# Two stages of a gated cross-attention network: combine in pairs of batches, output product from bf16 halves

### Which function is being tuned?

```python
x = x + tanh(g_xattn[0]) * cross_attention(layernorm(x), ctx, ...)
x = x + tanh(g_ffn[0])   * mixture_of_experts(layernorm(x), ...)
# third sublayer: auto-correlation attention, per batch
q, k, v = layernorm(x) @ Wq + bq, ctx @ Wk + bk, ctx @ Wv + bv
qf, kf = rfft(q over time), rfft(k over time)
c = qf.real * kf.real + 1j * -(qf.imag * kf.imag)
mean_value = mean(irfft(c) over heads and channels)       # one number per delay
weights, delay = top_k(mean_value, 9)
agg = sum_k softmax(weights)[k] * roll(v, -delay[k])
x = x + tanh(g_xattn[1]) * (agg @ Wo + bo)
x = x + tanh(g_ffn[1])   * ternary_ffn(layernorm(x), ...)
```

### What was edited?

In the combine stage VectorE and GpSimd work on pairs of batches: one copy names the rows of two batches, one pair of GpSimd operations makes the deviations of two, one copy keeps two sums. Gathers run eight batches ahead instead of four, `u` and `cf` have four slots, `xfT` two, and the products four PSUM banks. TensorE's order becomes context spectrum, row spectrum, product of the batch before, with the bias row first in the product; a product is reduced three to four batches later. In the stage of delayed values the output product is made from bf16 halves: `wvo` and `aT` are each split into a high and a low part, and the three products high-high, high-low and low-high are summed. ScalarE writes the high part, VectorE the low part; the product follows two batches behind its transform, with four banks for the transforms.

```diff
-    AHEAD = 4
+    AHEAD = 8
...
-    xb, cb, gb = banks[0:2], banks[2:4], banks[4:6]
+    xb, cb, gb = banks[0:2], banks[2:4], banks[4:8]
@@ GpSimd, combine @@
...
-                pool.tensor_scalar(ve[:, :], mv[:, p, 1:2], LN_EPS, 1.0, ALU.add, ALU.mult).then_inc(ves, 1)
+                pool.tensor_scalar(ve[:, :], mv[:, :, 1], LN_EPS, 1.0, ALU.add, ALU.mult).then_inc(ves, 1)
...
-                pool.tensor_tensor(rs[:, p:p + 1], ve[:, :], K.half[:, :], ALU.pow).then_inc(rss, 1)
+                pool.tensor_tensor(rs[:, :], ve[:, :], half2, ALU.pow).then_inc(rss, 1)
             for r in range(AHEAD):
-                gather(r, r)
-            deviation(0, 0)
-            for b, r, h in quads(pool, n):
-                if not last(b, n, 1):
-                    deviation(b + 1, (r + 1) % 2)
+                gather(r, r, r // 2)
+            deviations(0, 0)
+            for b, r, h in octets(pool, n):
+                if r % 2:
+                    continue
+                pr = 4 * h + r // 2
+                if not last(b, n, 2):
+                    deviations(b + 2, pr + 1)
                 if not last(b, n, AHEAD):
-                    gather(b + AHEAD, r)
+                    gather(b + AHEAD, r, pr + AHEAD // 2)
+                    gather(b + AHEAD + 1, r + 1, pr + AHEAD // 2)
@@ TensorE, combine @@
...
-            def product(b, p):
+            def product(b, p, k):
+                if not first(b, 4):
+                    pe.wait_ge(prods, b - 3)
+                pe.matmul(gb[k][:, 0:DX], dc[:, :], brow[:, :], start=True, stop=False)
                 pe.wait_ge(xfs, b + 1)
-                if not first(b, 2):
-                    pe.wait_ge(prods, b - 1)
                 for c in range(DC):
-                    pe.matmul(gb[p][:, 0:DX], xfT[:, c * P:(c + 1) * P], gm[:, c, :], start=c == 0, stop=False)
-                pe.matmul(gb[p][:, 0:DX], dc[:, :], brow[:, :], start=False, stop=True).then_inc(gmm, 1)
...
+            for b, r, h in quads(pe, n):
+                p = r % 2
+                context_spectrum(b, p, 2 * h + r // 2)
+                row_spectrum(b, p)
+                if not first(b, 1):
+                    product(b - 1, 1 - p, (r - 1) % 4)
@@ VectorE, combine @@
...
+                    name_rows(b + AHEAD, r)
+                    update(b + 2, k)
+                    reduce(b - 4, 0, r % 4, pr - 2)
+                    reduce(b - 3, 1, r % 4 + 1, pr - 2)
+                normalise(b, 0, pr)
+                    stats(b + 2, 0)
+                    update(b + 3, k + 1)
+                normalise(b + 1, 1, pr)
+                    stats(b + 3, 1)
+                    aggregate(b + 2, 0)
+                    aggregate(b + 3, 1)
+                    keep_sums(b - 4)
@@ delayed values: weights, TensorE, VectorE @@
...
-    wvo = sb("wvo", [P, DC, D])
+    wvo = sb("wvo", [P, 2, DC, D], BF16)
...
+                dve.tensor_tensor(wvo[:, 1, m, :], banks[1 + m][:, 0:D], wvo[:, 0, m, :], ALU.subtract
+                                  ).then_inc(w_high, 1)
...
-                for c in range(DC):
-                    mm = pe.matmul(ybank[p][:, 0:D], aT[:, p, c * P:(c + 1) * P], wvo[:, c, :],
-                                   start=c == 0, stop=c == DC - 1)
+                k = 0
+                for ap, wp in ((0, 0), (0, 1), (1, 0)):
+                    for c in range(DC):
+                        mm = pe.matmul(ybank[p][:, 0:D], aT[:, r, ap, c * P:(c + 1) * P], wvo[:, wp, c, :],
+                                       start=k == 0, stop=k == 3 * DC - 1)
+                        k += 1
...
-                if not first(b, 1):
-                    out(b - 1, 1 - p)
+                if not first(b, 2):
+                    out(b - 2, (r + 2) % 4)
...
+            def low_part(b, r):
+                dve.wait_ge(aTs, b + 1)
+                if not first(b, 4):
+                    dve.wait_ge(ymm, b - 3)
+                for c in range(DC):
+                    last = c * P - 1 if c else None
+                    cols = slice(c * P, (c + 1) * P)
+                    ins = dve.tensor_tensor(aT[:, r, 1, cols], abank[r][:, (c + 1) * P - 1:last:-1], aT[:, r, 0, cols],
+                                            ALU.subtract)
+                ins.then_inc(aTl, 1)
...
+            for b, r, h in quads(dve, n):
+                low_part(b, r)
+                if not first(b, 2):
+                    residual(b - 2, r % 2)
```

More of the change, by code:

```diff
@@ L1433, in combine_and_correlate @@
     cin = sb("cin", [P, 2, D])
-    u = sb("u", [P, 2, D])
+    u = sb("u", [P, 4, D])
     grow = sb("grow", [P, n])
@@ L1437, in combine_and_correlate @@
     xh = sb("xh", [P, 2, D])
[L1438 to L1442, removed]
-    xb, cb, gb = banks[0:2], banks[2:4], banks[4:6]
+    xfT = sb("xfT", [P, 2, DC * P])
+    cf = sb("cf", [P, 4, DX])
+    prod = sb("prod", [P, 2, DX])
+    pc = sb("pc", [P, 2])
+    st, mv, ve, rs = sb("st", [P, 2, 6]), sb("mv", [P, 2, 2]), sb("ve", [P, 2]), sb("rs", [P, 2])
+    xb, cb, gb = banks[0:2], banks[2:4], banks[4:8]
     ctl = [sem("ctx0"), sem("ctx1")]
@@ L1462, in _, with gather @@
         def _(pool):
-            def gather(b, r):
-                pool.wait_ge(ats, b + 1)
+            half2 = K.half[:, 0:1].broadcast_to([P, 2])
+            def gather(b, r, pr):
+                pool.wait_ge(ats, pr + 1)
                 if not first(b, AHEAD):
@@ L1470, in gather, with deviations, context_spectrum @@
                     in_offset=bass.IndirectOffsetOnAxis(ap=at[:, r:r + 1], axis=0)).then_inc(got[r], 16)
-            def deviation(b, p):
+            def deviations(b, pr):
                 if not first(b, 1):
-                    pool.wait_ge(rss, b)
-                pool.wait_ge(mvs, b + 1)
+                    pool.wait_ge(rss, pr)
+                pool.wait_ge(mvs, b + 2)
                 pool.sem_inc(K.passed, 1)
-                pool.tensor_scalar(ve[:, :], mv[:, p, 1:2], LN_EPS, 1.0, ALU.add, ALU.mult).then_inc(ves, 1)
-                pool.wait_ge(ves, b + 1)
-                if not first(b, 2):
-                    pool.wait_ge(xhs, b - 1)
-                pool.tensor_tensor(rs[:, p:p + 1], ve[:, :], K.half[:, :], ALU.pow).then_inc(rss, 1)
-            for r in range(AHEAD):
-                gather(r, r)
-            deviation(0, 0)
-            for b, r, h in quads(pool, n):
-                if not last(b, n, 1):
-                    deviation(b + 1, (r + 1) % 2)
+                pool.tensor_scalar(ve[:, :], mv[:, :, 1], LN_EPS, 1.0, ALU.add, ALU.mult).then_inc(ves, 1)
+                pool.wait_ge(ves, pr + 1)
+                if not first(b, 1):
+                    pool.wait_ge(xhs, b)
+                pool.tensor_tensor(rs[:, :], ve[:, :], half2, ALU.pow).then_inc(rss, 1)
+            for r in range(AHEAD):
+                gather(r, r, r // 2)
[6 more added lines that the diff above has]
+                    deviations(b + 2, pr + 1)
                 if not last(b, n, AHEAD):
-                    gather(b + AHEAD, r)
+                    gather(b + AHEAD, r, pr + AHEAD // 2)
+                    gather(b + AHEAD + 1, r + 1, pr + AHEAD // 2)
         @block.tensor
         def _(pe):
-            def spectra(b, p, h):
+            def context_spectrum(b, p, h):
                 pe.wait_ge(ctl[p], 16 * h + 16)
@@ L1498, in spectra, with row_spectrum @@
                 pe.matmul(cb[p][:, 0:D], dft[:, :], cin[:, p, :], start=True, stop=True).then_inc(cfmm, 1)
-                if not first(b, 1):
-                    product(b - 1, 1 - p)
+            def row_spectrum(b, p):
                 pe.wait_ge(xhs, b + 1)
@@ L1507, in spectra @@
                 mm.then_inc(xfmm, 1)
-            def product(b, p):
+            def product(b, p, k):
+                if not first(b, 4):
+                    pe.wait_ge(prods, b - 3)
+                pe.matmul(gb[k][:, 0:DX], dc[:, :], brow[:, :], start=True, stop=False)
                 pe.wait_ge(xfs, b + 1)
-                if not first(b, 2):
-                    pe.wait_ge(prods, b - 1)
                 for c in range(DC):
-                    pe.matmul(gb[p][:, 0:DX], xfT[:, c * P:(c + 1) * P], gm[:, c, :], start=c == 0, stop=False)
-                pe.matmul(gb[p][:, 0:DX], dc[:, :], brow[:, :], start=False, stop=True).then_inc(gmm, 1)
-            for b, p, h in steps(pe, n):
-                spectra(b, p, h)
-            product(n - 1, 1)
+                    mm = pe.matmul(gb[k][:, 0:DX], xfT[:, p, c * P:(c + 1) * P], gm[:, c, :], start=False,
+                                   stop=c == DC - 1)
+                mm.then_inc(gmm, 1)
+            for b, r, h in quads(pe, n):
+                p = r % 2
+                context_spectrum(b, p, 2 * h + r // 2)
+                row_spectrum(b, p)
+                if not first(b, 1):
+                    product(b - 1, 1 - p, (r - 1) % 4)
+            product(n - 1, 1, 3)
         @block.scalar
@@ L1525, in weigh @@
                 act.wait_ge(got[r], 16 * h + 16)
-                if not first(b, 2):
```

(158 more changed lines are left out.)

### What did one profiled run look like?

One profiled execution on the slowest core, in us unless ns is written; L12 is line 12 of the kernel. 1 busy time (PEld: TensorE's weight loads), 2 busy tenths in 40 slices (PEclk: granted clock), 3 DMA queues, 4 the chain that ended last, 5 costly groups with the idle time before them and its releaser, 6 DMA issues. The chain is left out here.

```text
span 3429.0 us, 92941 instructions
## 1 busy us (share of the span) xinstructions
PE 3000.6 (88%) x28905; PEld 2101.3 (61%) x29070; DVE 2233.0 (65%) x4836; ACT 1760.1 (51%) x3413; POOL 1124.4 (33%) x2246
## 2 busy tenths in 40 slices
PE   3999999999999420899999999969997988999998
PEld 2777777777777310566666666646664975555554
DVE  3888888888888696222222222237774338999997
ACT  1666666666666255222222222215552338888886
POOL 3233333333333177111011100017775802333333
PEclk7999999999999655999999999979998999999999
DMA  3555555555555132322122221114332653322232
GB/s 97 145 147 150 145 148 143 146 145 144 146 146 142 35 122 100 87 74 68 49 74 70 74 62 50 50 46 107 105 106 80 150 129 81 90 87 86 86 92 62
DMA packets 429021, 348.76 MB, mean 102 GB/s; under 512 B 197459, under 2 KB 404310, under 8 KB 428886
## 3 DMA queue, kind: packets, MB, share of 16 engines
q1 hardware_dynamic: 356342, 244.19, 27.5%
q0 software_dynamic: 16096, 48.25, 4.8%
q10 hardware_dynamic: 56448, 54.54, 4.7%
HBM read 164.73 MB, written 142.77 MB: 90 GB/s over the span
## 5 line engine op out<-in xcount | busy, mean ns | idle before, releaser
L1274 PE MATMUL d_hb<-d_tT,d_w 128*128 128x512 bf16 x1820 | 450.2, 382 | 145.3 <-DMA d_tT<-parts 107.6
L1332 DVE SCALAR_TENSOR_TENSOR d_hT<-d_hb,d_hT 128x512 bf16<-128x512 f32 x320 | 220.9, 692 | 541.8 <-ACT d_hT L1312 541.8
L1312 ACT ACTIVATE d_hT<-d_hb 128x512 bf16<-128x512 f32 x320 | 190.9, 597 | 548.0 <-PE d_hb L1274 547.2
L1286 PE MATMUL d_yb<-d_w,d_hT 128*128 128x256 bf16 x3840 | 460.7, 273 | 0.0
L1286 PEld LDWEIGHTS d_yb<-d_w,d_hT 128*128 128x128 bf16 x3840 | 376.8, 98 | 96.2 <-issue 0.8
L1274 PEld LDWEIGHTS d_hb<-d_tT,d_w 128*128 128x128 bf16 x1920 | 185.5, 98 | 329.2 <-issue 122.2
L786 DVE TENSOR_REDUCE a_negm<-a_s 128x8 f32<-128x1024 f32 x256 | 312.2, 1220 | 93.6 <-PE a_s L531 93.4
L687 ACT ACTIVATE a_pT<-a_st,a_maddT 128x1024 f32<-128x1024 f32 x256 | 285.1, 1114 | 3.0 <-PE a_st L545 1.8
L1896 PE MATMUL h_bank<-h_xT,h_wf 128*128 128x512 bf16 x960 | 251.1, 382 | 27.2 <-DMA h_xT<-parts 17.2
L1908 PE MATMUL h_bank<-h_wp,h_hT 128*128 128x256 bf16 x2048 | 265.1, 273 | 0.7 <-DVE h_hT L2117 0.7
L1908 PEld LDWEIGHTS h_bank<-h_wp,h_hT 128*128 128x128 bf16 x2048 | 200.3, 98 | 78.1 <-DVE h_hT L2117 1.0
(11 more groups left out here) (291 smaller groups left out, 6308.3 us busy)
## 6 DMA issues: line engine op xcount, KB each, us to landing
stacked<-a_stg SPq DMA_DIRECT2D x256, 128.0 KB
a_qst<-stacked SPq DMA_DIRECT2D x128, 192.0 KB
a_kst<-stacked SPq DMA_DIRECT2D x128, 192.0 KB
parts<-a_zeros SPq DMA_DIRECT2D x128, 160.0 KB
eout<-d_ys ACTq DMA_DIRECT2D x40, 512.0 KB
xres<-x SPq DMA_DIRECT2D x128, 128.0 KB, 2.8
a_cin<-ctx SPq DMA_DIRECT2D x128, 128.0 KB, 2.7
stacked<-a_stg ACTq DMA_DIRECT2D x128, 128.0 KB
```

The source lines that it names most:

```text
L1274: mm = pe.matmul(bank[:, 0:G], w1[:, ep, wp, c * FF + f * P:c * FF + (f + 1) * P], tT[:, p, tp, c, :], start=k == 0, stop=k == 5)
L1286: mm = pe.matmul(yb[s][:, 0:D], hT[:, f % RING, hp, s * P:(s + 1) * P], w2[:, ep, wp, f * D:(f + 1) * D], start=f == 0 and hp == 0 and wp ...
L1312: act.activation(hT[:, f % RING, 0, :], hb[f % 2][:, 0:G], ACT.Relu).then_inc(hh, 1)
L1332: dve.scalar_tensor_tensor(hT[:, f % RING, 1, :], hb[f % 2][:, 0:G], 0.0, hT[:, f % RING, 0, :], ALU.max, ALU.subtract).then_inc(hl, 1)
```

### What were the times without the change?

| | |
|---|---|
| time, median of 3 runs (lowest to highest) | 3427.88 us (3427.45 to 3435.11) |
| profiled execution: its own time / its span | 3430.59 us / 3429.0 us |
| TensorE matmul / weight load busy | 3000.6 / 2101.3 us |
| VectorE / ScalarE / GpSimd busy | 2233.0 / 1760.1 / 1124.4 us |
| granted TensorE clock, mean | 0.943 |

### What was expected?

Combine was taken as bound by VectorE and TensorE about level, delayed values by TensorE's streaming: 3428 - 59 (combine) + 6 (filling, draining) - 23 (bf16 halves) + 1 (splitting weights) = 3353 us, within 3330 to 3382.

### Faster or slower?

The kernel now needs 1.4% less time.

The changed kernel takes 3378.4 us (median of 4 runs, 3377.03 to 3385.85); before it was 3428.78 us in the runs beside it. The ratio is 0.9856, with a 95% interval of 0.9844 to 0.9868: 50 us, or 1.4%, faster. The profiled execution took 3377.03 us and has a span of 3375.4 us. The forecast was 3353 us within 3330 to 3382.

The account below looks back on a forecast made before the run.

Parts of the forecast that it names:

- The new order hides the wait for xfT: Combine stage: the row spectrum between xfT and its product hides the 0.44 us that the product's weight load waits.
- VectorE's work shrinks a little, and GpSimd has room: Combine stage: VectorE's 1.89 us per batch shrinks a little, two small copies serving pairs; SyncE, ScalarE and GpSimd have room.
- A period of 2.0 us, since TensorE needs 1.86: Combine stage: TensorE needs 1.86 us per batch, VectorE about level; 2.0 us instead of 2.46 saves 59 us.
- Filling and draining cost about 6 us: Combine stage: eight gathers of 0.99 us before the first deviation instead of four, and four reductions at the end.
- bf16 halves save 23 us, the split costs 1: Delayed values: six bf16 matmuls take 0.68 us instead of 0.86, saving 23 us; splitting the weights adds about 1 us.
- the share of busy transfers: Delayed values: transfers were expected to grow from 62% to about 72% busy.

### Why was the prediction right about the gain and wrong about its size?

The kernel became 50 us faster, 3378.4 us against a forecast of 3353 and near the upper end of the stated 3330 to 3382. The main cause is the combine stage, 328.4 to 293.4 us, and there it is two things that work only together: TensorE's new order, with the product behind the next row spectrum, and the work in pairs with its later reduction. With the old order put back and all else as changed, the stage took 341 us. With the new order and the later reduction but single batches, it took 328 us, with four and with eight gathers ahead.

1. *The new order hides the wait for xfT, ScalarE's copy of the row spectrum.* This held. In the old order row spectrum, ScalarE's copy, product and bias row form a chain of 2.46 us (2.52 with the old order put into the changed kernel), and in the changed kernel TensorE waits for nothing.

2. *VectorE's work shrinks a little, and GpSimd has room.* In the changed kernel it did: VectorE was busy 1.77 us per batch after 1.89, and GpSimd waited for VectorE. As the reason for the gain this step failed. It counted the pairs as two small copies saved, and read GpSimd's room from its busy share, 73 of 100 us before. In single batches, with the new order, the later reduction and eight gathers ahead, GpSimd's deviation and gather took 2.42 us per batch in the mean, hand-overs included, only 0.04 less than the chain that the new order removed; GpSimd's own turn was 2.2 to 2.3 us, and in two turns of three the deviation ran 0.2 to 0.3 us longer, until an update on VectorE had ended. And with the reduction at its old distance, the new order alone closed a loop between TensorE and VectorE and made the combine stage 55.5 us longer than before (383.9 against 328.4). The pairs were not trimming, they removed the second limit. That the forecast came near in spite of this is luck: the change did both, and only one was priced.

3. *A period of 2.0 us, since TensorE needs 1.86.* This is the term that was mis-sized: the period became 2.15 us, which is 19 of the 25 us by which the time was missed (0.15 x 128). The bias row was priced at 0.11 us by its columns. Its weights have 3 rows where all others have 128, and neither its load nor the next one is started ahead of its matmul. From start to start it took 0.21 us, and the row spectrum ahead of it and the product behind it 0.10 more than priced: about 0.4 us for the bias row in all, 0.3 more than its price. With the same bias row on 128 partitions TensorE's turn was 1.86 us, the priced figure, the mean period 1.91, and the kernel took 3346.5 us. VectorE was not level with TensorE at 2.15 (82% busy); it came near at 1.91 (91%).
   The trace of the kernel before already had it. Behind a product whose first weights are loaded at 2403.14 us come these two:

```profile
2404.21 0.09 PEld L1515 LDWEIGHTS e_bank<-e_brow,e_dc 3*128 3x128 bf16 x1 [0.33 <-issue]
...
2404.42 0.71 PE L1505 MATMUL e_bank<-e_dft,e_xh 128*128 128x128 f32 x4
```

   The bias row took 0.21 us there too, and the product ahead of it 1.07 from start to start, where 0.11 and 0.87 were priced.

   The Trainium skill, TensorE: Matmul & The Clock Gate, section The mechanism, has weight loads overlap running matmuls "only when row_grp differs", that is, when they use other strips of 32 rows. The traces do not agree: loads for the same 128 rows ran 0.11 to 0.21 us ahead, while the matmul before still ran, and the measurement decides.

4. *Filling and draining cost about 6 us.* This came near. In combine the first normalised row came 12.8 us after the stage's start instead of 8.0, with eight gathers of about 1.0 us ahead of it instead of four: 4.9 us.

5. *bf16 halves save 23 us, the split costs 1.* The prices held: 0.65 us for the six matmuls, 0.49 for the low part, 0.9 for the split. The stage saved only 15.3 us, 8 less than forecast, since the mean batch took 1.19 us where 1.12 was forecast and 1.10 was undisturbed. The forecast looked at the share of busy transfers (72% expected, 64% measured), not at how far ahead they are asked for. A load lands about 3 us after its issue, and with four slots at 1.1 us little is left of the lead. Eight slots brought the mean to 1.14 us and the kernel to 3371.6 us. With the output product in f32 in the same staging it took 3390.9 us, so the stage's gain is that of the halves.

The sum as measured: 3428.8 - 35.0 - 15.3 + 0.9 = 3379.4 us, 1 us from the median.

### What carries over to other kernels?

When a wait is to be taken away, work out the turn of each other engine from start to start, hand-overs and what holds it up included, and not from its busy share: here the next limit stood 0.04 us below the first, and then neither remedy showed anything alone. Moving a step later on one engine asked here for more distance on the engine that consumes it. Among matmuls of full height, a small one cost nearly four times its columns here; padding its weights with zeros to the same rows was worth 32 us.

### What was unexpected of the hardware?

A matmul with 3 rows of weights between matmuls of 128 added about 0.4 us to TensorE's turn, 0.11 of it streaming. Zeros down to 128 rows made the other 0.3 vanish (2.15 to 1.86 us), and the change between bf16 and f32, which stayed, had no part in it.

A GpSimd operation of 0.19 us took 0.41 to 0.48 us in 14 of 21 turns of the kernel with single batches and eight gathers ahead. Each of these began 0.05 to 0.13 us into VectorE's update of `xres` and ended 0.05 to 0.06 us behind it. Why was not tried.

In two runs with single batches in the combine stage, that with the old distance of the reduction and that with the later one and four gathers ahead, the last stage took 647 to 648 us instead of 608 to 610, though its code is the same. The timeline of the second shows VectorE standing still where its loop begins anew, with nothing that the profile names; it does so six times in the stage, about 78 us apart:

```profile
2932.93 1.08 DVE L2122 BATCH_NORM_STATS2 h_st<-xres 128x6 f32 x3 [2.78 <-issue]
2934.99 0.43 DVE L2122 BATCH_NORM_STATS2 h_st<-xres 128x6 f32 x1 [0.98 <-issue]
```

The kernel before and the run with eight gathers ahead do not show it. The granted clock of that stage's loop was 0.93 to 0.98 in these two runs (stretches of 100 us) and 1.00, the level of 2.4 GHz, in the changed kernel; a mean below 1.00 holds some time at 1.2 GHz, so part of the 38 us may be TensorE's slower clock behind each standstill. What sets it off was not tried. For these two runs the length of the combine stage was therefore compared, and not the time alone.
